# Router slots of batch 0, a sixth early first-layer product, and the expert biases as one pass over split rows

### What is the reference?

```python
def _L0_ffn_ref(input, Wg, W1, b1, W2, b2):
    logits = jnp.einsum('bsd,de->bse', input, Wg)
    probs = jax.nn.softmax(logits, axis=-1)
    top_vals, top_idx = jax.lax.top_k(probs, TOP_K)
    top_vals = top_vals / jnp.sum(top_vals, axis=-1, keepdims=True)
    onehot = jax.nn.one_hot(top_idx, E, dtype=input.dtype)
    mask = jnp.sum(onehot, axis=2)
    scores = jnp.sum(onehot * top_vals[..., None], axis=2)
    xm = input[None] * jnp.moveaxis(mask, -1, 0)[..., None]
    h = jax.nn.relu(jnp.einsum('ebsd,edh->ebsh', xm, W1) + b1[:, None, None, :])
    y = jnp.einsum('ebsh,ehd->ebsd', h, W2) + b2[:, None, None, :]
    return jnp.sum(y * jnp.moveaxis(scores, -1, 0)[..., None], axis=0)

x = _layernorm(x + _L0_attn_ref(x, ...), axis=-1)
x = _layernorm(x + _L0_ffn_ref(x, Wg, W1, b1, W2, b2), axis=-1)
```

### What was edited?

The router of batch 0 gets other slots, from its transposed rows on. `BEFORE_END` gets six slots where it had five, so that the first products of units 0 to 5 stand before slot 96 and those from unit 6 on come two slots earlier; the multiplication of unit 5 stands in slot 99 where it stood in slot 103. The biases of the experts' second layer, an fp32 product over 8 rows for each half of the tokens, become an fp32r product over 128 rows of which 24 are set and the rest is zero: the shares rounded, rounded again and their remainder, against the biases rounded, their remainder, and the rounded ones again. VectorE makes the bias rows at slot 90; for each batch ScalarE writes two groups of share rows (`share_high`) and VectorE the third (`share_low`). The product itself moves from `s + 4` to `s + 10` for batch 0 and from `s + 40` to `s + 50` for batch 1. The diff without its declarations:

```diff
-BEFORE_END = (89, 92, 94, 95, 95)
+BEFORE_END = (88, 90, 91, 94, 95, 95)
+    put(90, "bias_rows")
-            (82, ("first_scaled", 0)), (77, ("first_scaled", 1)), (83, ("rows_T",)),
-            (83, ("copy_rows",)), (82, ("split_rows",)), (86, ("logits",)), (85, ("copy_logits",)),
-            (87, ("logits_T",)), (87, ("less_max",)), (87, ("exp_logits",)), (87, ("find_top",)),
-            (89, ("place_shares",)), (91, ("weights_T",)), (91, ("copy_weights",)), (89, ("spread",))))
+            (82, ("first_scaled", 0)), (77, ("first_scaled", 1)), (84, ("rows_T",)),
+            (84, ("copy_rows",)), (82, ("split_rows",)), (86, ("logits",)), (87, ("copy_logits",)),
+            (89, ("logits_T",)), (87, ("less_max",)), (90, ("exp_logits",)), (87, ("find_top",)),
+            (89, ("place_shares",)), (93, ("weights_T",)), (93, ("copy_weights",)), (89, ("spread",)),
+            (94, ("share_high",)), (94, ("share_low",))))
-    put(s + 4, "biases_out", 0)
+    put(s + 10, "biases_out", 0)
 # the mixing of batch 1:
+            (s + 30, ("share_high",)), (s + 32, ("share_low",))))
-    put(s + 40, "biases_out", 1)
+    put(s + 50, "biases_out", 1)
 # GpSimd, early:
+            G.memset(share_rows[:, :].bitcast(F32), 0.0)
+            G.memset(b2_rows[:, :].bitcast(F32), 0.0).then_inc(rows_zeroed, 1)
 # TensorE:
             def biases_out(b):
-                pe.wait_ge(packed_loaded, 16)
-                pe.wait_ge(scT_copied, b + 1)
+                pe.wait_ge(b2_rows_set, 2)
+                pe.wait_ge(share_rows_done, b + 1)
                 for half in range(2):
                     at = slice(half * T // 2, (half + 1) * T // 2)
-                    mm = nc.tensor.matmul(y_half(b, half), packed[0:E, B2:B2 + C], scT[:, b, at], start=False, stop=False)
+                    mm = nc.tensor.matmul(y_half(b, half), b2_rows[:, :], share_rows[:, at], start=False, stop=False)
+                mm.then_inc(biases_done, 1)
 # ScalarE:
+            def share_high(b):
+                act.wait_ge(scT_copied, b + 1)
+                act.wait_ge(rows_zeroed, 1)
+                if b:
+                    act.wait_ge(biases_done, b)
+                for at in (0, ROWS):
+                    A(share_rows[at:at + E, :], scT[:, b, :], ACT.Identity).then_inc(share_high_done, 1)
 # VectorE:
+            def bias_rows():
+                dve.wait_ge(packed_loaded, 16)
+                dve.wait_ge(rows_zeroed, 1)
+                b2 = packed[0:E, B2:B2 + C]
+                link(V.tensor_copy(b2_rows[0:E, :], b2))
+                V.tensor_tensor(b2_rows[ROWS:ROWS + E, :], b2, b2_rows[0:E, :].bitcast(F32), ALU.subtract).then_inc(b2_rows_set, 1)
+                V.tensor_copy(b2_rows[2 * ROWS:2 * ROWS + E, :], b2).then_inc(b2_rows_set, 1)
+            def share_low(b):
+                dve.wait_ge(share_high_done, 2 * b + 1)
+                V.tensor_tensor(share_rows[2 * ROWS:2 * ROWS + E, :], scT[:, b, :], share_rows[0:E, :].bitcast(F32),
+                                ALU.subtract).then_inc(share_rows_done, 1)
```

More of the change, by code:

```diff
@@ L172, in plan @@
             (s + 23, ("logits_T",)), (s + 23, ("less_max",)), (s + 23, ("exp_logits",)), (s + 23, ("find_top",)),
-            (s + 25, ("place_shares",)), (s + 28, ("weights_T",)), (s + 28, ("copy_weights",)), (s + 28, ("spread",))))
+            (s + 25, ("place_shares",)), (s + 28, ("weights_T",)), (s + 28, ("copy_weights",)), (s + 28, ("spread",)),
+            (s + 30, ("share_high",)), (s + 32, ("share_low",))))
     first_hidden = [*BEFORE_END, *range(s + 5, s + 5 + 2 * (HU - len(BEFORE_END)), 2)]
@@ L270, in moe_attention_kernel @@
         scT = sb("scT", [E, B, T])
+        share_rows = sb("share_rows", [P, T], F32R)
+        b2_rows = sb("b2_rows", [P, C], F32R)
         sbc = sb("sbc", [P, E, T])
@@ L383, in moe_attention_kernel @@
         scT_copied = sem("scT_copied")
+        rows_zeroed = sem("rows_zeroed")
+        b2_rows_set = sem("b2_rows_set")
+        share_high_done = sem("share_high_done")
+        share_rows_done = sem("share_rows_done")
+        biases_done = sem("biases_done")
         h_done = sem("h_done")
@@ L420, in turn_bank, with y_bank @@
             return (M, ST[1] if b == B - 1 else M)[half]
+        def y_bank(b):
             return (("Y", Y), ("ST0", ST[0]))[b]
@@ L1126, in second_scaled @@
                     ins.then_inc(out_act_done, 1)
-            stages = {"first_scaled": first_scaled, "split_own": split_own, "put_rows": put_rows, "place_v": place_v, "split_high": split_high,
+            stages = {"share_high": share_high, "first_scaled": first_scaled, "split_own": split_own, "put_rows": put_rows, "place_v": place_v, "split_high": split_high,
                       "copy_pv": copy_pv, "copy_oT": copy_oT, "copy_rows": copy_rows, "copy_logits": copy_logits,
@@ L1343, in second_scaled @@
                 scaled(1, last_tiles(1), out_sb, out_done, range(NT // 2, NT))
-            stages = {"first_shift": first_shift, "gate_weights": gate_weights, "bias_through": bias_through, "neg_max": neg_max,
+            stages = {"bias_rows": bias_rows, "share_low": share_low, "first_shift": first_shift, "gate_weights": gate_weights, "bias_through": bias_through, "neg_max": neg_max,
                       "normalise": normalise, "first_norm": first_norm, "first_stats": first_stats,
```

### What does the profiler show before the change?

One profiled execution on the slowest core, in us unless ns is written; L12 is line 12 of the kernel. 1 busy time (PEld: TensorE's weight loads), 2 busy tenths in 40 slices (PEclk: granted clock), 3 DMA queues, 4 the chain that ended last, 5 costly groups with the idle time before them and its releaser, 6 DMA issues.

```text
span 174.0 us, 2915 instructions; the slowest of 8 cores (171.4 to 174.0 us)
## 1 busy us (share of the span) xinstructions
PE 153.0 (88%) x893; PEld 105.5 (61%) x893; DVE 110.7 (64%) x430; ACT 103.7 (60%) x203; POOL 57.4 (33%) x109
## 2 busy tenths in 40 slices
PE   6849989899989999788995879989999999999980
PEld 5548767566665656646663446537656656888850
DVE  5666988988788989485993250544844709844323
ACT  8687779667788766634766678213575445353211
POOL 7679408613448575130356113000300002200011
PEclk9987999999999999999999999999999999999998
DMA  1460585989519130000000001334400044470001
GB/s 32 152 145 11 170 251 165 309 209 240 150 25 265 46 93 0 0 0 4 0 2 0 0 4 38 100 122 152 80 0 0 2 97 146 140 167 0 0 0 60
DMA packets 8415, 14.69 MB, mean 84 GB/s; under 512 B 1456, under 2 KB 2736, under 8 KB 8144
## 3 DMA queue, kind: packets, MB, share of 16 engines
q1 hardware_dynamic: 8400, 14.51, 29.8%
HBM read 10.51 MB, written 3.70 MB: 82 GB/s over the span
## 4 chain that ended last, share of the span: by engine, by line
PE 62%; DVE 12%; ACT 7%; DMA 6%; issue 4%; POOL 1%; POOLq 0%; DVEq 0%; ACTq 0%
PE ps L888 10%; PE ps L785 9%; PE ps L756 8%; PE ps L800 7%; PE ps L914 7%; PE ps L919 6%; DMA sbc<-shares 6%; DVE ps L1207 5%; PE ps L730 3%; ACT queries L1046 2%; PE ps L926 1%; ACT probs L1056 1%; PE ps L739 1%; PE ps L841 1%; PE ps L769 1%
## 5 line engine op out<-in xcount | busy, mean ns | idle before, releaser
L1207 DVE CUSTOM_DVE_ANT_0 ps<-ps,neg 128x512 f32<-128x512 f32 (+3 forms) x128 | 59.4, 521 | 13.5 <-PE ps L756 13.3
L1056 ACT ACTIVATE probs<-ps 128x512 f32<-128x512 f32 (+1 forms) x96 | 45.7, 530 | 19.4 <-PE ps L785 19.3
L785 PE MATMUL ps<-queries,k_head 128*128 128x512 f32 (+3 forms) x128 | 38.1, 347 | 2.9 <-ACT queries L1046 2.9
L756 PE MATMUL ps<-k_head,queries 128*128 128x512 f32 (+3 forms) x128 | 37.8, 339 | 2.3 <-ACT k_head L1139 2.3
L631 POOL TENSOR_SCALAR_AFFINE_SELECT probs<-probs 128x128 f32<-128x128 f32 x64 | 24.7, 406 | 45.1 <-ACT probs L1056 37.0
L1096 ACT ACTIVATE hs<-ps,packed 128x512 f32<-128x512 f32 x32 | 22.0, 687 | 24.9 <-PE ps L888 24.6
L1316 DVE TENSOR_TENSOR hs<-hs,sbc 128x512 f32<-128x512 f32 x32 | 21.3, 688 | 24.4 <-DMA sbc<-shares 15.8
L785 PEld LDWEIGHTS ps<-queries,k_head 128*128 128x128 f32 x128 | 23.5, 188 | 17.7 <-ACT probs L1056 10.8
L666 POOL TENSOR_TENSOR rstd<-ve,minus_half 128x2 f32<-128x2 f32 (+1 forms) x6 | 6.0, 1005 | 57.4 <-DVE ve L1328 42.3
L756 PEld LDWEIGHTS ps<-k_head,queries 128*128 128x128 f32 x128 | 22.6, 194 | 3.9 <-DVE queries L1196 2.7
L800 PE MATMUL ps<-probs,v_aug 128*32 128x512 f32 (+3 forms) x256 | 23.2, 443 | 0.4 <-POOL probs L631 0.4
(11 more groups left out here) (140 smaller groups left out, 182.1 us busy)
## 6 DMA issues: line engine op xcount, KB each, us to landing
sbc<-shares SPq DMA_DIRECT2D x16, 256.0 KB, 3.9
stacks<-y1h SPq DMA_DIRECT2D x8, 256.0 KB, 3.5
k_head<-stacks SPq DMA_DIRECT2D x24, 48.0 KB
queries<-stacks SPq DMA_DIRECT2D x6, 192.0 KB, 3.3
stacks<-y1l SPq DMA_DIRECT2D x4, 256.0 KB, 4.0
sbc<-w_in SPq DMA_DIRECT2D x1, 1024.0 KB, 9.3
w<-w_in SPq DMA_DIRECT2D x1, 1024.0 KB, 5.8
wqk<-wqk_in SPq DMA_DIRECT2D x4, 128.0 KB, 3.2
```

Source lines behind the costliest of these rows:

```text
L756: mm = nc.tensor.matmul(max_bank(n)[1][:, at:at + P * (i + 1)], queries[:, NG * b + g, P * i:P * i + P], k_head[:, h, 0:P * (i + 1)], star ...
L785: mm = nc.tensor.matmul(score_bank(n)[:, at:at + T - P * i], k_head[:, GH * g + j, P * i:P * i + P], queries[:, NG * b + g, P * i:T], star ...
L1056: A(probs[:, gg % 2, j, at:at + width], score_bank(n)[:, 0:width], ACT.Exp).then_inc(exp_done, 1)
L1207: ins = V.tensor_tensor_reduce(scores, scores, neg[:, T - P * (i + 1):T], 1.0, MASKED, ALU.add, ALU.max, smax[:, GH * g + j, i:i + 1])
```

### What were the times without the change?

| | before |
|---|---|
| runs | 176.44 us median (175.0 to 178.12, n = 3) |
| profiled execution, own time | 175.71 us |
| its span, slowest core (all cores) | 174.0 us (171.4 to 174.0 us) |
| PE busy | 153.0 us (88%) |
| DVE, ACT, POOL busy | 110.7, 103.7, 57.4 us |
| on the chain that ended last | PE 62%, DVE 12%, ACT 7%, DMA 6% |

### What happened to the run time?

Run time went up by 0.83%.

| | before | changed |
|---|---|---|
| runs, median (lowest to highest), 20 of each | 175.78 us (175.0 to 179.28) | 177.93 us (175.79 to 190.81) |
| ratio | | 1.0083, 95% interval 1.0050 to 1.0116 |
| profiled execution, own time; its span | 175.71; 174.0 us | 178.6; 176.9 us |
| PE, DVE, ACT, POOL busy | 153.0, 110.7, 103.7, 57.4 us | 154.9, 113.2, 106.0, 57.9 us |

A forecast was written before the change was run, and what follows sets the result against it. Taken to bound the kernel in turn: batch 0's share broadcasts with in-order VectorE, then TensorE to about 165 us. Release 2.5 us later less 1.3 gained is 1.2 slower, counted as 0.7: 177.1 us, 8 in 10 between 175.0 and 179.2.

The forecast's parts named there:

- The place of the loss: Shares' two broadcasts, about 5 us each, then in-order VectorE, hold the normalised attention of batch 1; TensorE idles 1.17 us.
- The release, forecast 2.5 us later: End of TensorE's wait for the normalised attention of batch 1, at 117.78 us before; claimed to move by about 2.5 us.
- The start of the broadcasts: Router of batch 0: transposed logits and exponential stand behind more TensorE work, about 1.8 us later, passing through shares and broadcasts.
- the multiplication of unit 5 added: On VectorE, now ahead of the normalisation of batch 1's attention: claimed to delay it by 0.69 us.
- The feared delay of the last exponentials: ScalarE's two share copies and sixth relu late in the attention delay them; release moves 5 us, 180.2 us; slower by over 2%: 0.09.
- The gain, forecast 1.27 us: TensorE work taken from the stretch between release and about 165 us: 0.69 + 0.82 - 0.24 = 1.27 us.
- a sixth first product: One more first product taken from TensorE's full stretch behind the release: claimed gain 0.69 us.
- a cheaper bias pass: Batch 1's fp32 pass of 1.06 us becomes two fp32r passes of about 0.12 us each; batch 0's adds 0.24 us.
- some of the delay will be absorbed where TensorE waited within the router before, so I count 0.7 us: Router of batch 0: TensorE's earlier waits there take up part of the net 1.2 us loss, leaving 0.7 us.

### Why was the prediction half right?

**The main cause.** The change slows the kernel by 0.8% (1.0083, interval 1.0050 to 1.0116) because two of its parts cost more than the rest gains. The new router slots of batch 0 let the experts' shares come later, so that TensorE waits 0.8 to 3.0 us for the normalised attention of batch 1 on every core, where six of eight had no wait; and the zeroing of the two new tiles, 0.73 us on GpSimd ahead of the stacking of the queries, holds back the attention (its causal cuts come 0.71 us later on core 4, 0.38 us on core 0). With the old router slots put back the ratio was 1.0039 (1.0012 to 1.0067); with the zeroings moved to an idle time of GpSimd and the new slots kept, 1.0098 (1.0055 to 1.0140); with both edits, 0.9969 (0.9944 to 0.9994), clear of either alone. So the two together cost 1.1%, and the sixth early product with the new bias pass gains 0.3%.

**The place of the loss** was forecast: the shares' broadcasts, then a VectorE held in order, then a TensorE that waits for the normalised attention of batch 1, until what is here called the release. The prediction took it for the binding wait of the kernel before. That holds for the core that the page shows (1.17 us); six of the other cores had none. The change made it one on all of them.

**The release, forecast 2.5 us later,** came 1.05 us later on core 0. The start of the broadcasts moved by 1.65 us (forecast 1.8), of which 0.38 us goes with the later attention; the multiplication of unit 5 added 0.60 us (forecast 0.69); and the two broadcasts took 8.57 us in this execution for 9.77 before, which was not forecast. The feared delay of the last exponentials by more work on ScalarE, which was to move the release by 5 us, did not come: the copy of the attention's last values started 0.61 us later (111.81 us for 111.20).

**The gain, forecast 1.27 us** for a sixth first product moved ahead of the release and a cheaper bias pass, was 0.75 us on core 0: from the release to the last turn of the output 48.78 us for 49.53. It came on every core: from the release to the end of the span all eight took 56.1 to 56.4 us before, and the five whose clock stayed took 55.4 to 55.6 us after. The products are as priced (a sixth first product at 0.69, the bias pass 0.23 for 1.06 us). What was missing goes with a new wait of 0.7 us in the router of batch 1 for its weights, on all eight cores and on none before; that the removed products had filled this time was not tested (TensorE's waits on core 0 of the changed kernel, 122 to 166 us; us in total, times, longest):

```profile
PE ps L889 <- DVE sc L1349: 0.7, 1, 0.7
```

**The step that failed** is the last of the sum, "some of the delay will be absorbed where TensorE waited within the router before, so I count 0.7 us", out of 1.2. On core 0, for which it was worked out, some was: TensorE's waits for the router's stages of batch 0 fell from 3.0 to 1.0 us, the slots moved the broadcasts by 1.3 us instead of 1.8, and with the shorter broadcasts the span went from 174.0 to 174.4 us only. But the measured loss is 0.83% of 175.78, 1.5 us, twice the forecast, because the time is that of the slowest of eight cores, another one now, and two terms are not in the sum at all. The first is the zeroings, which the prediction never priced: put alone into the kernel before, they cost 1.0028 (1.0004 to 1.0052), 0.5 us. The second is the clock: at the end of the long wait it falls to half on three cores, which then took 11.4 to 11.6 us from the release to the router's transposes of batch 1, where core 0, with a wait of 2.85 us and the full clock, took 10.1; from the release to the end of the span they took 56.8 to 57.0 us for the 55.4 to 55.6 of the others. In the profiled executions the slowest core has 2.9 us more than before (176.9 for 174.0): its release is 2.2 us later than the latest of before, the clock costs it 1.5 us, and the gain takes 0.75 off. That 177.1 us lies near the measured time is luck in part: a release forecast too late made up for terms that were left out, and the forecast started from 176.44 us where the median of more runs is 175.78.

**Which cores are slow.** Stretches of half the clock are not new. Ahead of the last 10 us the kernel before has one on six of its eight cores (at 12 to 16 us, 30 to 34 or 94 to 100) and none on the other two, which end first. In the changed kernel cores 3, 6 and 7 have two, one early and one behind the long wait. Of the 64 cores in the eight profiled executions of this case six took over 174.5 us, and these are the six with two such stretches: the three named, one with the zeroings moved alone (175.1 us) and two with the wait filled by products without use (175.5 and 176.2 us), whose second stretch lies in the router of batch 0. That the second stretch alone makes them slow is not shown, as their releases come late too.

**What stays open.** How the 1.1% divides. With the early zeroings in place the router slots cost 0.4% (1.0083 against 1.0039, intervals that overlap), without them 1.3% (1.0098 against 0.9969); moving the zeroings gave 0.7% with the old slots (1.0039 against 0.9969) and nothing that can be measured while the long wait was there. With the wait filled by products without use, no clock fell behind it and the ratio was 1.0056 (1.0023 to 1.0088), too near to 1.0083 to say what the clock's share of the ratio is. The later release alone, without the router's other moves, was not tried.

### What carries over to other kernels?

Price every instruction of a change by what waits behind it at its own place: a zeroing of 0.7 us on an engine that is a third busy set the attention back by 0.4 to 0.7 us, because it stood in the opening, and at slot 66 it lies in idle time. On several cores read the wait that you mean to move on each core: a wait of 1.2 us on the slowest and none on six others is slack on those six, which the change may eat up. Where products are moved ahead of a wait, ask what else had been filling time behind it.

### What did the runs show of the hardware?

The granted clock of TensorE fell to half, 1.2 GHz, at the end of single waits of 2.48 to 2.99 us (cores 3, 6 and 7 of the changed kernel, core 6 with the zeroings late) and came back within the next 4 to 6 us; with waits of 2.42 and 2.85 us on other cores it did not fall. It also fell within the router of batch 0, where TensorE's longest wait was 1.6 us in the kernel before (cores 2, 3 and 5; the other five had the same wait and kept the clock) and 0.6 us with the wait filled (cores 2 and 6). Core 2 of the kernel before:

```profile
94.00:98.00 4.00, 4.00 (x19) 1.49 (x20) 0.69 (x1) 1.57 (x3) 0.58 (x2) 0.62 0.02 4
```

So like waits give unlike ends from core to core, and the slowest of eight cores finds the bad case. Of the 5.4 us between cores 7 and 4 of the changed kernel (176.9 and 171.5 us) 1.5 us come behind the release, where the clock differs, and 3.9 us ahead of it. The Trainium skill's page "TensorE: Matmul & The Clock Gate", section "HAM oscillation — how this bites in real kernels", tells of products that start throttled after each wait for a transfer; this trace agrees with it for the wait that ends with the broadcasts on three of its eight cores (waits of 2.57 to 2.99 us), and not on the other five (0.78 to 2.85 us). With the wait filled by products without use, the clock stayed at 1.00 there on all eight.
